# Full-width passes in the expert loop, late weights paced by the loop, half of the last sums on TensorE

## The chip, the cores and the metric

The kernel runs on one core of one Trainium2 chip. The metric is device time in microseconds (us). The median of three runs of the kernel before is 195.25 us (195.18 to 197.79). One more execution was profiled; it took 197.54 us, and all rows below are from it.

## The reference

Inputs are 1024 tokens (4 batches of 256) of width H = 256, and a context. The computation, all in f32:

```python
# attention-like part: layernorm of x, kv = ctx @ W_k.T + b_k, two einsums,
# a normalised and affine 256x256 score per batch, softmax over it
x = x + softmax(norm(((norm(x) @ kv) @ kv.T) * scale) * gamma + beta)
# mixture of experts on n = layernorm(x): 32 experts, top 4, inner width 192
logits = n @ router_w.T + router_b
rw = softmax(top4(logits)) * 1.8
routed = sum over the 4 chosen experts e of rw_e * (silu(n @ gate_e.T) * (n @ up_e.T)) @ down_e.T
shared = (silu(n @ sg.T) * (n @ su.T)) @ sd.T
out = x + routed + shared
```

Each of the 1024 tokens goes to 4 of 32 experts, so there are 4096 routed rows, about 128 per expert.

## The kernel before, in words

**Up to the routing (0 to about 57 us).** Attention, the layernorms, the router and the shared expert are computed tile by tile (8 tiles of 128 tokens). ACT squares each tile of scores with a running sum (`square`) for the variance that DVE needs (`sim_argument`). Then the top 4 of each token are turned into lists of tokens by expert: DVE and ACT make one-hot rows (`row_hot`, 32 of them, 9 on ACT), PE multiplies them (`make_lists`) after 5 of the 8 down products of the shared expert (`EARLY_DOWNS`), and DVE reads the result into indices (`gather_rows`, L1260). All activations of x after the attention are written to DRAM (`rows_d`).

**The expert loop.** There is one pass of the loop for each pair of experts, m = 0 to 15. Each expert takes a tile of 128 rows. POOL gathers the rows of a tile from DRAM by an indirect DMA (`gather`, L432; eight tiles ahead, `RING` 8) and later writes the products back to DRAM by another (`scatter`, L438). For a pair, PE does in this order: `up(m)` (gates of both experts into bank `ps_g`, ups into `ps_h`), transposes of the next pair's rows (`rows_T`, L882), and `down(m-1)` into `ps_y`. The inner width of 192 is cut into 128 and 64. In `up`, the 128-wide parts are full passes (L896), and the 64-wide rests of the two experts are put beside each other in the array, one in columns 0 to 63 and one in 64 to 127 (L900, `tile_position`). In `down`, the 128-wide part is a full pass (L930), and the rests of the two experts use array rows 0 to 63 and 64 to 127 (L932). An f32 matmul shows as two instructions in the trace; a transpose shows as one. ACT takes the silu of the gates (`silu`, L642) and copies the transposed rows (L636); DVE multiplies ups by gates (`product`, L1344) and copies the result of `down` to `y` (`evict`, L1356). `up(m)` waits for `product(m-2)` and for ACT's copies; `evict(j)` waits until `scatter(j-4)` has landed. DVE also works out, in pairs 1 to 8, the lists of rows that did not fit an expert's 128; `make_spill_lists` is PE's part of it after pair 8.

**Weights.** All weights are read by DMAs on SP's queue, in order of issue: six groups of four experts (the last two groups after the rows were written to DRAM), then experts 28 to 30 once the attention scores are read (`z_ready`), 24 to 27 after `idx_done` (`load_late`, L345 to L347), then four sets of weights for the spilled rows as their places come free (`load_spill`, L368 to L370; SP waits there for `r_dn`, the count of finished downs), with expert 31 (`LAST`) between them.

**Spilled rows.** After the loop, at most `OFTEN` = 2 pairs of tiles with spilled rows are usual; more are skipped by a branch (L993 on PE). In a pair, `spill_up` twice, transposes, `spill_down`. The trace shows two such pairs.

**The end.** When all scatters have landed, SP reads the 4096 rows back in the order of the tokens (`landing`, 4 MB, six DMAs, `CHUNKS`). DVE scales each of the 32 blocks of 128 x 256 by its weight and adds it to the residual (L1420), four dependent steps for each of the 8 tiles. Four DMAs write the output as pairs of tiles are done.

Of the kernel before, what the change touches and what calls it, by code (L numbers as in the profile page):

```python
# [49 lines left out]
CHUNKS = ((0, 1), (1, 2), (2, 4), (4, 6), (6, 7), (7, 8))  # L50
# [14 lines left out]
def build(nc, x, xT, ctxT, wkT, bk, gamma, beta, w_sh, router_b, w_gu, w_da, w_db, out):  # L65
    es = ExitStack()
    with es:
# [44 lines left out]
        ctx_sum = scratch(D + 1, B)  # L112

# [84 lines left out]
        gate = sb("gate", [P, 2 * I])  # L198
        sg = gate.rearrange("p (n i) -> p n i", n=2)
        h = sb("h", [P, 2 * I])  # L200
        hT = sb("hT", [P, 4 * P])
        y = sb("y", [P, 4, H])
        act_T = [h[:, 0:2 * I], hT[:, 0:2 * I]]
# [41 lines left out]
        y_in, final, out_done = [sem(f"y_in{n}") for n in range(len(CHUNKS))], sem("final"), sem("out_done")  # L245
# [13 lines left out]
        def w_down1(e):  # L259

            at = e % 2 * I1
            return wdb[at:at + I1, e // 2, :]

# [40 lines left out]
        def _(sp):  # L304
# [87 lines left out]
            for n, (a, b) in enumerate(CHUNKS):  # L392
                sp.dma_start(landing[:, a:b, :, :], yv[:, a:b, :, :]).then_inc(y_in[n], 16)
# [3 lines left out]
            for q in range(4):  # L397
                sp.wait_ge(final, 2 * q + 2)
                sp.dma_start(ov[:, 2 * q:2 * q + 2, :], xres[:, 2 * q:2 * q + 2, :]).then_inc(out_done, 16)
# [76 lines left out]
        def _(act):  # L476
# [122 lines left out]
            a.preload_act_table_set("silu_and_others")  # L599
            copy_xT(6)  # L600
            shared_silu(0)
# [20 lines left out]
            shared_silu(7)  # L622
            shared_copy(2)
            shared_copy(3)
            act.wait_ge(s_gu, NT)
            distances(26, 29)
            row_hot(26, 29)
            shared_copy(4)
            distances(29, 32)
            row_hot(29, 32)  # L630
            for s in range(5, NT):
                shared_copy(s)
# [5 lines left out]
            def silu(m):  # L638
# [3 lines left out]
                a.activation(gate[:, :], ps_g[m % 2][:, 0:2 * I], ACT.Silu).then_inc(m_silu, 1)  # L642
# [46 lines left out]
            a.activation(w4[:, :, :], w4[:, :, :], ACT.Exp).then_inc(wexp_done, 1)  # L689

        @block.tensor
        def _(pe):
# [192 lines left out]
            def up(m):  # L885
# [34 lines left out]
            def down(m):  # L920
# [10 lines left out]
                for n in range(2):  # L931
                    t.matmul(ps_y[n][:, 0:H], made[n * I1:(n + 1) * I1, BOTH:BOTH + P], w_down1(2 * m + n), start=False, stop=True).then_inc(r_dn, 1)  # L932
# [16 lines left out]

            def spill_pair(q):  # L950
                a, b = 2 * q, 2 * q + 1
                if q >= OFTEN:
                    rows_T(NE + a)
                    rows_T(NE + b)
# [516 lines left out]
```

## Time and profile before

| what | value |
|---|---|
| median of 3 runs | 195.25 us |
| profiled execution's own time | 197.54 us |
| its span, first to last instruction | 195.8 us |
| PE / DVE / ACT / POOL busy | 79% / 49% / 30% / 40% of the span |
| mean granted TensorE clock | 0.917 of full |
| DMA | 47.54 MB, mean 243 GB/s |

The span is the time from the first to the last instruction of the profiled execution; its own time is 1.7 us above it. The profiled execution is 2.3 us above the median of the runs. A busy share is an average over stages that have different limits. In the timelines a line holds consecutive instructions of one kind: start, length, engine, line, what is written from what, and the count.

### The profile page before, as it was taken

The numbers are of one execution on the slowest core, as the hardware profiler recorded it, in microseconds if no ns is written. First come the engines' busy times: TensorE is split into PE (matmuls) and PEld (weight loads), VectorE is DVE, ScalarE is ACT, GpSimd is POOL, SyncE is SP. The second block draws the span as 40 slices with busy tenths as digits, with TensorE's granted clock in tenths as the row PEclk, the third lists the DMA queues.
The fourth block names the chain that finished last, engine by engine and source line by source line (L and its number), as shares of the span: only waits on it lengthen the run. The fifth ranks groups of instructions, "written<-read, shape, count | busy, mean of one in ns | idle before, by whom it ended". The sixth has DMA issues, their size and how long they took to land.

```text
span 195.8 us, 3503 instructions
## 1 busy us (share of the span) xinstructions
PE 155.6 (79%) x1166; PEld 101.8 (52%) x1168; DVE 95.3 (49%) x325; ACT 58.9 (30%) x190; POOL 78.0 (40%) x92
## 2 busy tenths in 40 slices
PE   3999998999981889999999999999999899400000
PEld 1454444566530677777777777887777542100000
DVE  3388698698380011767556732222122232304994
ACT  2045876995900122221122112221222132300000
POOL 5041000000057600777877776677676353300000
PEclk9999999999997579999999999999999999975555
DMA  2899999989999994223599997999942130119961
GB/s 90 211 373 386 329 342 344 343 306 342 330 354 306 341 342 150 64 96 95 168 277 317 333 345 221 322 324 343 345 139 82 54 107 30 53 47 366 397 238 60
DMA packets 20537, 47.54 MB, mean 243 GB/s; under 512 B 3298, under 2 KB 11874, under 8 KB 19490
## 3 DMA queue, kind: packets, MB, share of 16 engines
q1 hardware_dynamic: 17058, 37.82, 58.3%
q0 software_dynamic: 3456, 9.44, 14.3%
q8 instruction: 11, 0.18, 0.4%
q14 instruction: 12, 0.10, 0.2%
HBM read 40.44 MB, written 6.82 MB: 241 GB/s over the span
## 4 chain that ended last, share of the span: by engine, by line
PE 66%; DVE 13%; DMA 8%; ACT 7%; issue 2%; POOL 2%; POOLq 1%; DVEq 0%; ACTq 0%
PE ps_g L896 9%; PE ps_h L896 9%; PE ps_y L930 7%; DVE xres L1420 7%; PE ps_y L932 5%; PE ps_g L900 5%; PE ps_x L882 5%; PE ps_h L900 5%; DMA xn<-rows_d,idx 4%; PE ps_g L916 3%; PE ps_x L746 3%; DMA y_d<-y,to 2%; ACT xn L506 2%; DMA wgu<-y_d 2%; PE ps_y L943 1%
## 5 line engine op out<-in xcount | busy, mean ns | idle before, releaser
L432 POOL DMA_INDIRECT xn<-rows_d,idx x36 | 35.1, 976 | 46.3 <-DVE idx L1260 35.6
L438 POOL DMA_INDIRECT y_d<-y,to x36 | 37.3, 1036 | 33.3 <-DVE y L1356 27.2
L1356 DVE COPY y<-ps_y 128x256 f32<-128x256 f32 x36 | 13.6, 420 | 27.5 <-PE ps_y L932 23.0
L636 ACT ACTIVATE xgT<-ps_x 128x256 f32<-128x256 f32 x36 | 12.0, 381 | 35.4 <-PE ps_x L882 33.8
L642 ACT ACTIVATE gate<-ps_g 128x384 f32<-128x384 f32 x16 | 7.9, 491 | 43.5 <-PE ps_g L900 43.5
L896 PE MATMUL ps_g<-xgT,wgu 128*128 128x128 f32 x128 | 19.4, 297 | 1.1 <-ACT xgT L636 0.6
L896 PE MATMUL ps_h<-xgT,wgu 128*128 128x128 f32 x128 | 19.5, 297 | 0.0
L896 PEld LDWEIGHTS ps_g<-xgT,wgu 128*128 128x128 f32 x128 | 16.3, 199 | 6.0 <-issue 5.2
L1420 DVE SCALAR_TENSOR_TENSOR xres<-wgu,w,xres 128x256 f32<-128x256 f32 x32 | 13.8, 482 | 8.6 <-DMA wgu<-y_d 8.2
L896 PEld LDWEIGHTS ps_h<-xgT,wgu 128*128 128x128 f32 x128 | 16.3, 199 | 2.9 <-issue 2.9
L882 PE MATMUL ps_x<-ident,xn 128*128 128x128 f32 x72 | 12.4, 294 | 5.6 <-DMA xn<-rows_d,idx 5.6
L1344 DVE TENSOR_TENSOR h<-ps_h,gate 128x384 f32<-128x384 f32 x8 | 4.5, 558 | 24.3 <-PE ps_h L900 13.5
L882 PEld LDWEIGHTS ps_x<-ident,xn 128*128 128x128 f32 x72 | 7.7, 144 | 9.2 <-issue 9.2
L1344 DVE TENSOR_TENSOR hT<-ps_h,gate 128x384 f32<-128x384 f32 x8 | 4.5, 558 | 15.5 <-issue 8.0
L900 PE MATMUL ps_g<-xgT,wgu 128*64 128x128 f32 x128 | 11.0, 295 | 0.0
L900 PE MATMUL ps_h<-xgT,wgu 128*64 128x128 f32 x128 | 10.9, 294 | 0.0
L930 PE MATMUL ps_y<-wda,hT 128*128 128x256 f32 x32 | 8.3, 382 | 0.6 <-DVE y L1356 0.6
L930 PE MATMUL ps_y<-wda,h 128*128 128x256 f32 x32 | 8.2, 380 | 0.0
L427 POOL TENSOR_TENSOR wgu<-wgu 64x256 f32<-64x256 f32 x4 | 2.9, 732 | 13.4 <-DMA wgu<-in_beta 8.5
L900 PEld LDWEIGHTS ps_g<-xgT,wgu 128*64 128x64 f32 x128 | 7.0, 141 | 2.0 <-issue 0.2
L900 PEld LDWEIGHTS ps_h<-xgT,wgu 128*64 128x64 f32 x128 | 7.0, 141 | 2.0 <-issue 0.2
L746 PE MATMUL ps_x<-wide,ones 128*128 128x512 bf16 x16 | 5.2, 495 | 3.2 <-POOL wide L418 3.2
(217 smaller groups left out, 243.9 us busy)
## 6 DMA issues: line engine op xcount, KB each, us to landing
wgu<-in_w_gu SPq DMA_DIRECT2D x6, 1536.0 KB, 13.1
wgu<-in_w_gu SPq DMA_DIRECT2D x24, 384.0 KB, 11.0
wda<-in_w_da SPq DMA_DIRECT2D x25, 128.0 KB, 10.5
wda<-in_w_da SPq DMA_DIRECT2D x6, 512.0 KB, 13.5
wgu<-y_d SPq DMA_DIRECT2D x4, 512.0 KB, 7.1
wgu<-y_d SPq DMA_DIRECT2D x2, 1024.0 KB, 7.6
wdb<-in_w_db SPq DMA_DIRECT2D x25, 64.0 KB, 11.2
wdb<-in_w_db SPq DMA_DIRECT2D x12, 128.0 KB, 14.7
```

The costliest lines, as they stand in the source:

```text
L432: g.indirect_dma_start(xg[j % RING], None, rows_d, bass.IndirectOffsetOnAxis(ap=idx[:, j:j + 1], axis=0)).then_inc(gathered[j % RING], 16)
L438: g.indirect_dma_start(y_d, bass.IndirectOffsetOnAxis(ap=to[:, j:j + 1], axis=0), y[:, j % 4, :], None).then_inc(scattered[j % 4], 16)
L636: a.activation(xgT[:, j % 2, :, :], ps_x[j % 2][:, 0:HC * P].rearrange("p (c t) -> p c t", c=HC), ACT.Copy).then_inc(r_xTc, 1)
L746: t.matmul(sim_bank(0)[:, :], ones[:, :], wide[:, :], start=True, stop=True)
L882: last = t.transpose(ps_x[j % 2][:, c * P:(c + 1) * P], xg[j % RING][:, c * P:(c + 1) * P], ident[:, :])
L896: t.matmul(bank[:, i * P:(i + 1) * P], w_up(2 * m + i, c)[:, at:at + I0], xgT[:, i, c, :], start=(c == 0), stop=(c == HC - 1))
L900: last = t.matmul(bank[i * I1:(i + 1) * I1, BOTH:BOTH + P], w_up(2 * m + i, c)[:, at + I0:at + I], xgT[:, i, c, :], start=(c == 0), stop=( ...
L930: t.matmul(ps_y[n][:, 0:H], made[:, n * P:(n + 1) * P], w_down0(j), start=True, stop=False)
L932: t.matmul(ps_y[n][:, 0:H], made[n * I1:(n + 1) * I1, BOTH:BOTH + P], w_down1(2 * m + n), start=False, stop=True).then_inc(r_dn, 1)
L1344: v.tensor_tensor(act_T[m % 2], ps_h[m % 2][:, 0:2 * I], gate[:, :], ALU.mult).then_inc(m_act, 1)
L1356: v.tensor_copy(y[:, j % 4, :], ps_y[j % 2][:, 0:H]).then_inc(r_y, 1)
L1420: ins = v.scalar_tensor_tensor(xres[:, k, :], landing[:, k, c, :], w4[:, k, c:c + 1], xres[:, k, :], ALU.mult, ALU.add)
```

## The change

**The loop's passes are all full width.** The host reorders the gate and up weights of an expert to gate (192), the up rest (64), up first part (128). The 64 gate rests and 64 up rests then form one block of 128 columns: one full-width pass block writes them into `ps_g` beside the gates. ACT takes the silu in two instructions, DVE multiplies in three. The down rests are stored with zeros in the other half of the rows (`act_T`, memset once), so that each down rest is a full 128-row pass against `wdb[:, m, :]`, which holds the rests of both experts.

**Late weights.** Experts 24 to 30 are each loaded after one more pair's gates (`m_gate`) instead of before the loop.

**Before the loop.** The variances of tiles 4 and 5 go from ACT (`square`) to DVE (`bn_stats`); `values(0)` moves up behind `one_hot(0)`; one silu goes ahead of a copy; ACT makes 6 of the one-hot rows instead of 9; `make_lists` runs after 4 shared downs instead of 5.

**Spilled rows.** The first `spill_up` goes ahead of `down(15)`, and the third ahead of the first pair's second transposes.

**The end.** The read-back is 10 DMAs (`PIECES`): the first and the last tile in halves. Tiles 1, 3, 5, 7 are summed by PE: ACT makes 16 diagonal matrices with the weights, PE accumulates `diag(w) @ rows` over the 4 routes in PSUM, and DVE adds the sum. Before that PE runs 36 matmuls whose result is not used (`IDLE_END`). DVE does the other four tiles as before.

```diff
+ON_PE = (1, 3, 5, 7)
+PIECES = ((0, 0, 2), (0, 2, 4), (1, 0, 4), (2, 0, 4), (3, 0, 4), (4, 0, 4), (5, 0, 4), (6, 0, 4), (7, 0, 2), (7, 2, 4))
+ADD_ORDER = (0, 2, 1, 4, 3, 6, 5, 7)
+IDLE_END = 36
-ROWS_ON_ACT = (13, 14, 15, 26, 27, 28, 29, 30, 31)
+ROWS_ON_ACT = (13, 14, 15, 29, 30, 31)
-EARLY_DOWNS = 5
+EARLY_DOWNS = 4
+UP0 = I0 + 2 * I1
...
-            sp.wait_ge(z_ready, NT)
-            for e in range(NEXT, LAST):
-                load_late(e)
-            sp.wait_ge(idx_done, 1)
-            for e in range(LATE, NEXT):
+            for e in range(LATE, LAST):
+                sp.wait_ge(m_gate, e - LATE + 1)
                 load_late(e)
...
             exponential(0)
-            square(4)
             exponential(1)
-            square(5)
             exponential(2)
+            exponential(3)
             square(6)
-            exponential(3)
             square(7)
...
-                a.activation(gate[:, :], ps_g[m % 2][:, 0:2 * I], ACT.Silu).then_inc(m_silu, 1)
+                a.activation(gate[:, 0:BOTH], ps_g[m % 2][:, 0:BOTH], ACT.Silu)
+                a.activation(gate[I1:2 * I1, BOTH:2 * BOTH], ps_g[m % 2][0:I1, BOTH:2 * BOTH], ACT.Silu).then_inc(m_silu, 1)
...
+            act.wait_ge(w4_ready, 1)
+            for k in ON_PE:
+                for c in range(TOPK):
+                    last = a.activation(weight_matrix(k, c), ident[:, :], ACT.Copy, scale=w4[:, k, c:c + 1])
+                last.then_inc(scales_ready, 1)
...
-                for bank, at, done in ((ps_g[n], 0, m_gate), (ps_h[n], I, m_up)):
+                for bank, to_col, at, done in ((ps_g[n], 0, 0, None), (ps_g[n], BOTH, I0, m_gate), (ps_h[n], 0, UP0, m_up)):
                     for i in range(2):
                         for c in range(HC):
-                            t.matmul(bank[:, i * P:(i + 1) * P], w_up(2 * m + i, c)[:, at:at + I0], xgT[:, i, c, :],
-                                     start=(c == 0), stop=(c == HC - 1))
-                    for c in range(HC):
-                        for i in range(2):
-                            last = t.matmul(bank[i * I1:(i + 1) * I1, BOTH:BOTH + P], w_up(2 * m + i, c)[:, at + I0:at + I],
-                                            xgT[:, i, c, :], start=(c == 0), stop=(c == HC - 1), tile_position=(0, i * I1))
-                    last.then_inc(done, 1)
+                            last = t.matmul(bank[:, to_col + i * P:to_col + (i + 1) * P], w_up(2 * m + i, c)[:, at:at + P], xgT[:, i, c, :],
+                                            start=(c == 0), stop=(c == HC - 1))
+                    if done is not None:
+                        last.then_inc(done, 1)
...
-                    t.matmul(ps_y[n][:, 0:H], made[n * I1:(n + 1) * I1, BOTH:BOTH + P], w_down1(2 * m + n), start=False, stop=True).then_inc(r_dn, 1)
+                    t.matmul(ps_y[n][:, 0:H], made[:, BOTH + n * P:BOTH + (n + 1) * P], wdb[:, m, :], start=False, stop=True).then_inc(r_dn, 1)
...
+            with pe.If(n_pairs > 0):
+                spill_up(0)
+            down(PAIRS - 1)
+            for q in range(OFTEN):
+                with pe.If(n_pairs > q):
+                    spill_up(2 * q + 1)
+                    spill_first(q)
+                    if q + 1 < OFTEN:
+                        rows_T(NE + 2 * q + 2)
+                        rows_T(NE + 2 * q + 3)
+                if q + 1 < OFTEN:
+                    with pe.If(n_pairs > q + 1):
+                        spill_up(2 * q + 2)
+                with pe.If(n_pairs > q):
+                    spill_second(q)
+                    spill_down(q)
...
+            for _ in range(IDLE_END):
+                t.matmul(ps_g[0][:, :], ones[:, :], wide[:, :], start=True, stop=True)
+            for k in ON_PE:
+                pe.wait_ge(scales_ready, ON_PE.index(k) + 1)
+                for n, (tile, c, d) in enumerate(PIECES):
+                    if tile == k:
+                        pe.wait_ge(y_in[n], 16)
+                        for a in range(c, d):
+                            last = t.matmul(sum_bank(k)[:, 0:H], weight_matrix(k, a), landing[:, k, a, :], start=(a == 0), stop=(a == TOPK - 1))
+                last.then_inc(y_summed, 1)
...
+                made, rests = act_T[m % 2], ps_g[m % 2]
+                v.tensor_tensor(made[:, 0:BOTH], ps_h[m % 2][:, 0:BOTH], gate[:, 0:BOTH], ALU.mult)
+                for i in range(2):
+                    cols = slice(BOTH + i * P, BOTH + (i + 1) * P)
+                    last = v.tensor_tensor(made[i * I1:(i + 1) * I1, cols], rests[I1:2 * I1, cols], gate[I1:2 * I1, cols], ALU.mult)
+                last.then_inc(m_act, 1)
...
+            def add_sum(k):
+                dve.wait_ge(y_summed, ON_PE.index(k) + 1)
+                v.tensor_tensor(xres[:, k, :], sum_bank(k)[:, 0:H], xres[:, k, :], ALU.add).then_inc(final, 1)
```

## Rows read from the trace of the kernel before

**Rows 1.** The page: GB/s moved, in 40 slices of 4.9 us.

```profile
GB/s 90 211 373 386 329 342 344 343 306 342 330 354 306 341 342 150 64 96 95 168 277 317 333 345 221 322 324 343 345 139 82 54 107 30 53 47 366 397 238 60
```

**Rows 2.** Chain of waits, one pair in mid loop: start us, us, what.

```profile
99.78 1.09 PE ps_g L896 x8
100.87 0.59 PE ps_g L900 x8
...
103.14 0.59 PE ps_x L882 x4
103.72 0.87 PE ps_y L930 x4
104.59 0.63 PE ps_y L932 x4
```

**Rows 3.** Timeline of PE in the same pair, windows that begin inside a block.

```profile
100.04 0.83 PE L896 MATMUL ps_g<-xgT,wgu 128*128 128x128 f32 x6
...
103.23 0.49 PE L882 MATMUL ps_x<-ident,xn 128*128 128x128 f32 x3
103.56 1.03 PE L930 MATMUL ps_y<-wda,hT 128*128 128x256 f32 x4
```

**Rows 4.** Line L896 in one block: ns of one pass, min/median/max, and first and last start.

```profile
L896 PE MATMUL ps_g<-xgT,wgu x8: 275/275/377, 99.7 to 100.6; 128*128 128x128 f32 x8
```

**Rows 5.** Chain of waits, from the first gathers to the second pair.

```profile
56.81 7.11 DMA xn<-rows_d,idx
...
65.24 2.05 PE ps_g L896 x8
...
72.53 1.16 PE ps_g L896 x8
```

**Rows 6.** Timeline of PE at the loop's start; in brackets idle before.

```profile
62.71 0.66 PE L882 MATMUL ps_x<-ident,xn 128*128 128x128 f32 x2 [4.86 <-DMA xn<-rows_d,idx]
```

**Rows 7.** Busy time by stretch: PE, PEld, DVE, ACT, POOL, then clock, DMA share, GB/s.

```profile
64.00:71.00 7.00, 6.42 (x34) 5.30 (x34) 0.00 (x0) 0.88 (x2) 2.88 (x4) 0.50 1.05 341
```

**Rows 8.** Gathers issued from 54 to 75 us, of line L432: landing.

```profile
DMA to landing us min/median/max: 6.3/6.4/7.2
```

**Rows 9.** Scatters from 78 to 90 us, of line L438: lengths and landing.

```profile
L438 POOL DMA_INDIRECT y_d<-y,to x4: 984/1004/1687, 78.8 to 85.5; - x4
...
DMA to landing us min/median/max: 2.4/2.8/3.1
```

**Rows 10.** Timeline of POOL in mid loop, a gather and the next round's gather.

```profile
98.74 0.99 POOL L432 DMA_INDIRECT xn<-rows_d,idx  x1 [0.30 <-issue]
...
103.90 0.99 POOL L432 DMA_INDIRECT xn<-rows_d,idx  x1 [0.30 <-PE ps_x L882]
```

**Rows 11.** Chain of waits after the loop.

```profile
154.99 0.42 DVE y L1356
...
168.85 0.43 DVE y L1356
...
170.83 4.22 DMA y_d<-y,to
...
175.07 3.81 DMA wgu<-y_d
...
178.98 0.49 DVE xres L1420
179.50 0.50 DVE xres L1420
```

**Rows 12.** The 32 last sums on DVE, in the timeline of DVE.

```profile
178.98 14.25 DVE L1420 SCALAR_TENSOR_TENSOR xres<-wgu,w,xres 128x256 f32<-128x256 f32 x32 [8.20 <-DMA wgu<-y_d]
```

**Rows 13.** Line L993, the branch of PE behind the spilled pairs.

```profile
L993 PEldq COMPARE_BRANCH  x1: 3385/3385/3385, 168.2 to 168.2; - x1
```

**Rows 14.** The page's costliest groups: the loop's product on DVE.

```profile
L1344 DVE TENSOR_TENSOR h<-ps_h,gate 128x384 f32<-128x384 f32 x8 | 4.5, 558 | 24.3 <-PE ps_h L900 13.5
```

**Rows 15.** Timeline of PE: passes of the same kind as the 36 idle ones.

```profile
42.61 1.24 PE L838 MATMUL ps_x<-wide,ones 128*128 128x512 bf16 x5
```

More of the change, by code:

```diff
@@ L262, in w_down1, with weight_matrix, sum_bank @@
             return wdb[at:at + I1, e // 2, :]
+        def weight_matrix(k, c):
+            at = ON_PE.index(k) * TOPK + c
+            return xnT.rearrange("p c t -> p (c t)")[:, at * P:(at + 1) * P]
+        def sum_bank(k):
+            return (ps_h[0], ps_h[1], ps_g[1], ps_g[0])[ON_PE.index(k)]
         def spill_slot(s):
@@ L391, in _ @@
             yv = y_d[0:ROUTES, :].rearrange("(p k c) h -> p k c h", p=P, c=TOPK)
-            for n, (a, b) in enumerate(CHUNKS):
-                sp.dma_start(landing[:, a:b, :, :], yv[:, a:b, :, :]).then_inc(y_in[n], 16)
+            for n, (k, c, d) in enumerate(PIECES):
+                sp.dma_start(landing[:, k, c:d, :], yv[:, k, c:d, :]).then_inc(y_in[n], 16)
             for u in range(RING):
@@ L622, in _ @@
             shared_silu(7)
+            distances(29, 32)
+            act.wait_ge(s_gu, NT)
+            row_hot(29, 32)
             shared_copy(2)
             shared_copy(3)
[L625 to L631, printed above, removed]
+            for s in range(4, NT):
                 shared_copy(s)
@@ L982, in _ @@
                     make_spill_lists()
-            down(PAIRS - 1)
             pe.wait_ge(spill_ready, 1)
             n_pairs = t.value_load(spills[0:1, 0:1], min_val=0, max_val=SPILL_PAIRS)
-            def spill_pairs(first, end):
-                for q in range(first, end):
+            with pe.If(n_pairs > 0):
[4 more added lines that the diff above has]
+                    spill_up(2 * q + 1)
+                    spill_first(q)
+                    if q + 1 < OFTEN:
[5 more added lines that the diff above has]
+                with pe.If(n_pairs > q):
+                    spill_second(q)
+                    spill_down(q)
+            with pe.If(n_pairs > OFTEN):
+                for q in range(OFTEN, SPILL_PAIRS):
                     with pe.If(n_pairs > q):
                         spill_pair(q)
-            spill_pairs(0, OFTEN)
-            with pe.If(n_pairs > OFTEN):
-                spill_pairs(OFTEN, SPILL_PAIRS)
+            for _ in range(IDLE_END):
[8 more added lines that the diff above has]
+                last.then_inc(y_summed, 1)
         @block.vector
@@ L1185, in values, with after_one_hot @@
                 v.tensor_scalar(lists3[:, half(n), :], oh3[:, half(n), :], token_weight, None, ALU.mult).then_inc(values_ready, 1)
+            def after_one_hot(n):
+                dve.wait_ge(oh_ready, n + 1)
+                values(n)
             def place_products(n):
@@ L1235, in _ @@
             top_values(6)
-            values(0)
             top_experts(6)
@@ L1274, in _ @@
                 shared_sum(s)
+            for made in act_T:
+                v.memset(made[I1:2 * I1, BOTH:BOTH + P], 0.0)
+                zeroed = v.memset(made[0:I1, BOTH + P:2 * BOTH], 0.0)
+            link(zeroed)
             def spill_starts():
@@ L1417, in _, with add_routes @@
                                         wsum[:, :].unsqueeze(2).to_broadcast([P, NT, TOPK]), ALU.mult, ALU.mult))
+            dve.sem_inc(w4_ready, 1)
             def add_route(k, c):
[L1420 to L1433 removed]
+                return v.scalar_tensor_tensor(xres[:, k, :], landing[:, k, c, :], w4[:, k, c:c + 1], xres[:, k, :], ALU.mult, ALU.add)
+            def add_routes(k):
+                for n, (tile, first, end) in enumerate(PIECES):
+                    if tile == k:
+                        dve.wait_ge(y_in[n], 16)
+                        for c in range(first, end):
+                            if c < TOPK - 1:
+                                link(add_route(k, c))
+                            else:
+                                add_route(k, c).then_inc(final, 1)
+            def add_sum(k):
+                dve.wait_ge(y_summed, ON_PE.index(k) + 1)
+                v.tensor_tensor(xres[:, k, :], sum_bank(k)[:, 0:H], xres[:, k, :], ALU.add).then_inc(final, 1)
+            for k in ADD_ORDER:
+                if k in ON_PE:
+                    add_sum(k)
+                else:
+                    add_routes(k)
 def kernel(x, ctx_512, L0_xattn_W_k, L0_xattn_b_k, L0_xattn_ln_gamma, L0_xattn_ln_beta, L0_ffn_router_w,
```

79 lines of the change are left out of this document (40 added, 39 removed).

## Prediction

> **What bounds the kernel now.** I read the chain of waits in order of time; it has four stretches. Up to 57 us engines alternate. From 57 to 72.5 us PE waits for gathers and then computes slowly. From 72.53 to 154.99 us it is PE without a gap, fifteen equal rounds of 5.44 us and one piece of 0.9 us for the spill lists, which is what remains of the 82.46 [rows 2, 5, 11]. From 168.85 us on, where the last down is done, it is DMA and DVE [rows 11, 12]. The change touches all four.
>
> **The loop's round.** In a round the chain shows 1.09 us for 8 full passes and 0.59 us for 8 tiled ones, that twice, then transposes 0.59, four wide passes of the downs 0.87 and four tiled ones 0.63: 5.44 us [rows 2]. But inside a block a full pass starts every 0.111 us: in a window that begins inside a block, 6 passes last 0.83 us, of which the last takes 0.275, so (0.83 - 0.275) / 5 [rows 3, 4]. Eight of them need 0.89 us, not 1.09. Where two kinds of full-width passes meet, no start is late: three transposes from 103.23 last 0.49, so they step by 0.11 too, the last starts at 103.45, and the first down at 103.56 [rows 3]. So the time lost lies where tiled and full passes meet, six times in a round. Wide passes have twice the columns and take 0.87 / 4 = 0.22 each [rows 2]. After the change a round has 24 narrow full passes (2.67), 4 transposes (0.44) and 8 wide ones (1.74): **4.85 us**, I use 4.84, 0.60 less.
> The row of the tiled downs, 0.63 us for four passes, against 0.87 for full ones, says that tiles themselves do save here: 0.24 us, included in the 0.60 [rows 2]. The Trainium skill, TensorEngine Tiling (Array Packing), Theoretical Speedup, gives up to 2x for two tiles, which speaks against giving them up; the same page, Key Properties, says "Mode switching requires drain". By the first rule alone a round would be 6.07 us, by both it is the one above; the trace agrees with both, and the late starts outweigh the gain.
>
> **What could take the loop's gain back: POOL.** A round of two gathers and two scatters takes POOL 103.90 - 98.74 = 5.16 us when it never waits [rows 10]. That hid under 5.44, and does not under 4.84. A scatter was once 0.7 us longer, 1687 ns [rows 9], and I count two such. POOL falls behind by 0.32 us a round and 1.6 once, less the 0.9 us of the spill lists, 4.9 us by pair 13. Gathers run four pairs ahead: one issued a scatter's time before round m's scatters must land 7.1 us after those start (1.5 rounds less the two transposes), and the second of a round is issued 1.3 us ahead; its landing takes between 2.8 us on a free DMA [rows 9] and 6.4 on one with a long queue [rows 8], and I take 5. That allows 3.4 us. The last two rounds have no gathers, so POOL catches up. PE loses 4.9 - 3.4, **1.3 us** rounded down for the lighter DMA at the end; bounds 0 and 4.9. DVE gets three products for one of 0.56 us [rows 14]; by the width that is about 0.4 + 0.2 + 0.2, done some 4 us before `down` needs it, and ACT's second silu ends before the ups do. The cover is the round between `up(m)` and `down(m)`. Fifteen rounds: 15 x 0.60 - 1.3 = **7.6 us less**.
>
> **The loop's start.** The second gather is issued at 56.81 and lands after 7.1 us [rows 5]; scatters on a free DMA land in 2.8 [rows 9]. The cause is the weights in front. Groups 4 and 5 (2.4 MB each) and the rows (1 MB) were issued from 40.9 us on; at some 335 GB/s [rows 1] these 5.8 MB last until about 58.5. Behind them the late weights now follow at once (341 GB/s until 71, [rows 7]); paced, they don't. So the queue runs dry near 58.7, the first two gathers land near 60 and 60.7, PE transposes at 60.4 instead of 62.71 [rows 6] and starts `up(0)` at 62.2 instead of 65.24 [rows 5]: 3.0 us. A gather earlier by the head's gain (below) would not change this, for the DMA has no gap there.
> PE idled 4.86 us before 62.71 [rows 6], and from 64 to 71 the granted clock was 0.50, the 1.2 GHz level [rows 7]: the gates' 8 passes took 2.05 us and not 1.09 [rows 2, 5]. With `EARLY_DOWNS` 4 one more shared down (1.4 us) stands behind `make_lists`, and PE ends near 58.9; the idle time is about 1.5 us, with short transposes until 62.2. I take it that the clock stays at 2.4 GHz: From `up(0)`'s start to `up(1)`'s it is now 7.3 us [rows 5]; at full clock the 24 passes take 2.8, and the transposes and the wait for ACT's copies of them 1.2: 4.0, another 3.3 less. **6.3 us less** up to the second pair, 66.2 for 72.53. The late loads now run beside pairs 0 to 6, a stretch in which the DMA moved 64 to 168 GB/s [rows 1]: hidden; each is needed four to nine rounds later. On SP's queue all spill loads stand behind them. The last late one issues with pair 6's gates, near 92 us, the first spill load did at 95: no delay, and the spill loads end by about 140 again, before their use near 150.
>
> **The head.** Two squares leave ACT ahead of a sum for which DVE idles, and two statistics enter DVE's gap: a small gain. DVE's three more one-hot rows and ACT's earlier ones, ahead of two shared copies, cost about as much as the moved `values(0)` and silu give. An operation on a tile is 0.3 to 0.5 us, so I bound the head by -1 and +0.5 us. All of it ends in the first gathers, where the full DMA queue hides it: 0 of its own.
>
> **After the loop.** From the last eviction in the loop to the last spill's is 13.86 us [rows 11]. `spill_up(0)` ahead of `down(15)` fills a wait of 0.6; but `spill_up(2)` then waits for ACT's copies, and tiled and full passes meet more often (about six times by 0.1 to 0.2 us). I take **0.4 us more**, bounds -0.6 and +1.5.
> **The end.** The last scatter landed 4.22 us after its issue [rows 11], others in 2.8 [rows 9]. Nothing in the change aims at this; from 0 to 1.5 us less, I take **0.7**. Then 32 sums last 14.25 us on DVE, with 8.20 of waiting before [rows 12]. The 4.2 MB arrive at 366 to 397 GB/s [rows 1], first tile at 178.9 [rows 11], the last by 188.5. DVE now has 16 dependent sums of 0.52 [rows 11] and four additions of about 0.5, 10.3 us, so arrival is the limit. After the last half tile: two f32 products on PE (four passes, 0.87 [rows 2]), an addition (0.5), and the output (2.6 us from DVE's last end at 193.2 to 195.8). 188.5 + 0.9 + 0.5 + 0.5 for the semaphores and DVE's queue + 2.6 = 193.0: **2.8 us less**. PE must be ready: the branch takes 3.4 us from 168.2 [rows 13]; five passes like the 36 idle ones take 1.24 us with the last one's tail, 0.22 each [rows 15], so 36 take 7.9 and end near 180 in this frame; tile 1 arrives at 180.4. At the lower clock it would be some 187 and cost about 3. ACT's 16 copies (half a loop copy's width, some 0.3 each, 4.5 us) run from 170.5 under the read-back.
>
> **The sum.** -6.3 - 7.6 + 0.4 - 0.7 - 2.8 = -17.0. On the profiled execution's own 197.54 us this gives 180.5; the median of the runs was 2.3 lower, and the same step from 195.25 gives **178.3 us**.
>
> **Rivals.**
> 1. Clock falls at the loop's start (idle is shorter, yet before `up(0)` PE has little work): +3.3, 181.6. Chance 0.22.
> 2. POOL binds from the third round on, because landings of 6 to 7 us return [rows 8]: +3.6, 181.9. Chance 0.15.
> 3. The late starts are not from mixing widths but belong to every block: the round keeps 3 x 1.09 + 0.59 + 2 x 0.87 = 5.60, POOL never binds, 178.3 + 15 x 0.76 - 1.3 = 188.4. Against it is the join of transposes and downs [rows 3]. Chance 0.06.
> 4. **Slower than before:** tiles halve the time and full passes for the rests double it, with late starts kept: round 5.44 + 0.63 = 6.07, over 16 rounds 178.3 + 16 x 1.23 - 1.3 = 196.7. It decides above a round of about 5.98. Against it: 0.87 for four full wide passes beside 0.63 [rows 2]. This is the first rule of the tiling page taken alone. Chance 0.02.
> 5. The end: PE's idle passes last beyond the arrival, +3, 181.3. Chance 0.10.
> My forecast has 0.45.
>
> **Range.** Low: scatter 0.8, POOL 1.3, loop's start 0.8, tail 1.0 less: 174.4. High: rivals 1 and 2 together and the tail, 178.3 + 3.3 + 3.6 + 1.1 = 186.3. I give 174.5 to 186.0. About 2% (3.9 us) is what a measurement here can tell from no change; only rivals 3 and 4 come near: faster 0.95, same 0.04, slower 0.01.
>
> **What would show it.** Rounds of 4.84 in PE's chain, 5.16 late in the loop with PE waiting for gathers; `up(0)` starting at 62 at clock 1.0; ten or so us between the first and last sums with DVE waiting for DMA and PE. I am wrong if rounds stay above 5.2 throughout, if spill weights arrive after PE reaches them, or if DVE's last sum waits for PE and not for the DMA.

## The result and the profile after

The median of ten runs of the changed kernel is 189.8 us (185.54 to 191.2), that of the kernel before, beside it, 197.26 us (195.18 to 197.95). The runs of the changed kernel lie in two groups, four of twelve (with the profiled ones) at 185.5 to 186.8 us and eight at 189.7 to 191.2, and why they do is half of what follows. In the list of the runs the four quick ones stand first and the eight others all behind them, so they don't count as twelve independent draws. The ratio compares the quicker group with before: 0.946, with a 95% interval of 0.9395 to 0.9531; the two medians alone give 0.962. The change is faster, as forecast, but 189.8 lies above the forecast's 178.3 and above its range of 174.5 to 186.0.

The profiled execution took 186.78 us, of the quicker group; its forecast was 180.5. Its page: the span, then the granted clock in tenths and the GB/s, in slices of 4.6 us.

```profile
span 185.0 us, 3451 instructions
...
PEclk9999999999999759999999999999999999978999
...
GB/s 82 235 357 391 299 358 353 307 336 330 330 311 328 155 114 140 146 237 213 214 213 250 290 300 353 354 368 357 348 349 331 150 98 19 64 60 261 342 379 153
```

After the thirteenth slice the rate falls from 328 to 155 and 114: the late weights are no longer in front, where [rows 1] kept 341 and 342 for two slices more. The clock still falls there, to 7 and 5.

PE's timeline at the loop's start (start us, us, instructions; in brackets the idle time before), and one line on the first gathers, how long after their issue they landed:

```profile
49.98 0.70 PE L790 MATMUL ps_g<-wda,hT 128*128 128x256 f32 x2 [1.12 <-ACT hT L554]
...
62.13 0.66 PE L895 MATMUL ps_x<-ident,xn 128*128 128x128 f32 x2 [2.96 <-DMA xn<-rows_d,idx]
...
64.33 3.75 PE L909 MATMUL ps_g<-xgT,wgu 128*128 128x128 f32 x16 [0.52 <-issue]
...
70.45 2.05 PE L909 MATMUL ps_g<-xgT,wgu 128*128 128x128 f32 x16 [0.59 <-ACT xgT L643]
```

```profile
DMA to landing us min/median/max: 6.8/6.8/6.8
```

Against [rows 5, 6] the first transposes come 0.58 us earlier, `up(0)` 0.91 and `up(1)` 2.08. Forecast were 6.3. The first 16 of `up(0)`'s 24 passes last 3.75 us, at the 1.2 GHz level (granted clock 0.50 from 64 to 68 us); in mid loop they last 1.78, as the chain of waits shows for one round:

```profile
80.40 1.78 PE ps_g L909 x16
82.18 0.89 PE ps_h L909 x8
83.08 0.44 PE ps_x L895 x4
83.51 0.87 PE ps_y L940 x4
84.38 0.86 PE ps_y L942 x4
```

This is the 4.84 of the forecast, against the 5.44 of [rows 2]. The first line of the timeline above, an idle 1.12 us ahead of 49.98, looks harmless; the experiments speak against that. The chain after the loop:

```profile
145.40 1.43 PE ps_g L926 x16
...
149.58 0.81 DVEq L1467
...
151.32 0.33 PE ps_h L963
...
160.48 0.43 DVE y L1421
...
162.45 3.77 DMA y_d<-y,to
...
169.00 8.95 DMA wgu<-y_d
...
178.09 3.88 PE ps_g L1028 x16
182.00 0.42 DVE xres L1500
```

From the end of `down(14)`, the last down in the loop's rounds (145.40), to the last spill eviction (160.48) it is 15.08 us, where [rows 11] had 13.86; the last scatter lands after 3.77 for 4.22; and from that eviction to the span's end it is 24.52 us for 26.95. The change in the span, part by part:

| part | forecast | profiled |
|---|---|---|
| up to `up(1)` | -6.3 | -2.1 |
| 15 rounds and spill lists (82.46 to 74.95) | -7.6 | -7.5 |
| tail | +0.4 | +1.2 |
| last scatter | -0.7 | -0.45 |
| end | -2.8 | -2.0 |
| sum | -17.0 | -10.8 |

The 11.5 us between 178.3 and 189.8 are these 6.2, then 3.0 by which the median of the runs lies above this execution, and 2.3 by which the forecast had put it below one: ten runs of the kernel before have their median at 197.26, only 0.3 under its profiled 197.54, and not at the 195.25 of three.

### The profile page after: what moved, and what is told of

Its sections match the earlier page's. It is cut to its first block, busy times and chain, and to the rows that moved or that the text cites. A ratio compares the mean times of both kernels' runs of the same rounds, so it can differ in the third digit from the quotient of the medians.

```text
span 185.0 us, 3451 instructions
## 1 busy us (share of the span) xinstructions
PE 164.1 (89%) x1105; PEld 119.3 (64%) x1108; DVE 101.8 (55%) x357; ACT 66.1 (36%) x212; POOL 77.8 (42%) x92
## 4 chain that ended last, share of the span: by engine, by line
PE 61%; DMA 13%; POOL 7%; ACT 7%; issue 5%; DVE 2%; SPq 1%; DVEq 1%; POOLq 1%; ACTq 0%
PE ps_g L909 13%; DMA xn<-rows_d,idx 7%; PE ps_y L940 6%; PE ps_h L909 6%; PE ps_y L942 6%; DMA wgu<-y_d 5%; PE ps_x L895 4%; POOL xn L444 3%; PE ps_x L759 3%; POOL y_d L450 3%; PE ps_g L752 2%; PE ps_g L926 2%; PE ps_g L1028 2%; DMA y_d<-y,to 2%; SPq L405 1%
## 5 line engine op out<-in xcount | busy, mean ns | idle before, releaser
L909 PE MATMUL ps_g<-xgT,wgu 128*128 128x128 f32 x256 | 33.2, 285 | 1.1 <-ACT xgT L643 0.6
L909 PEld LDWEIGHTS ps_g<-xgT,wgu 128*128 128x128 f32 x256 | 32.5, 200 | 2.4 <-issue 0.9
L649 ACT ACTIVATE gate<-ps_g 128x256 f32<-128x256 f32 x16 | 6.1, 383 | 49.3 <-PE ps_g L909 49.3
L643 ACT ACTIVATE xgT<-ps_x 128x256 f32<-128x256 f32 x36 | 12.2, 381 | 13.5 <-PE ps_x L895 13.4
L1486 DVE SCALAR_TENSOR_TENSOR xres<-wgu,w,xres 128x256 f32<-128x256 f32 x16 | 7.8, 485 | 11.0 <-DMA wgu<-y_d 10.6
L1403 DVE TENSOR_TENSOR h<-ps_h,gate 128x256 f32<-128x256 f32 x8 | 3.4, 424 | 17.1 <-PE ps_h L909 15.3
L1021 PE MATMUL ps_g<-wide,ones 128*128 128x512 bf16 x35 | 9.4, 437 | 3.0 <-issue 3.0
L1021 PEld LDWEIGHTS ps_g<-wide,ones 128*128 128x128 bf16 x36 | 3.9, 110 | 8.5 <-issue 5.4
L1403 DVE TENSOR_TENSOR hT<-ps_h,gate 128x256 f32<-128x256 f32 x8 | 3.4, 424 | 9.7 <-PE ps_h L909 9.7
L942 PE MATMUL ps_y<-wdb,h 128*128 128x256 f32 x32 | 8.2, 379 | 0.0
L942 PE MATMUL ps_y<-wdb,hT 128*128 128x256 f32 x32 | 8.2, 379 | 0.0
## 6 DMA issues: line engine op xcount, KB each, us to landing
wdb<-in_w_db SPq DMA_DIRECT2D x12, 128.0 KB, 14.5
```

The costliest lines, as they stand in the source:

```text
L643: a.activation(xgT[:, j % 2, :, :], ps_x[j % 2][:, 0:HC * P].rearrange("p (c t) -> p c t", c=HC), ACT.Copy).then_inc(r_xTc, 1)
L909: last = t.matmul(bank[:, to_col + i * P:to_col + (i + 1) * P], w_up(2 * m + i, c)[:, at:at + P], xgT[:, i, c, :], start=(c == 0), stop=(c ...
L942: t.matmul(ps_y[n][:, 0:H], made[:, BOTH + n * P:BOTH + (n + 1) * P], wdb[:, m, :], start=False, stop=True).then_inc(r_dn, 1)
L1021: t.matmul(ps_g[0][:, :], ones[:, :], wide[:, :], start=True, stop=True)
L1403: v.tensor_tensor(made[:, 0:BOTH], ps_h[m % 2][:, 0:BOTH], gate[:, 0:BOTH], ALU.mult)
L1486: return v.scalar_tensor_tensor(xres[:, k, :], landing[:, k, c, :], w4[:, k, c:c + 1], xres[:, k, :], ALU.mult, ALU.add)
```

## The experiments

All times are set against runs of the kernel before on the same chip. Ratios are given with their 95% intervals; 0.001 of it is 0.2 us.

**e1_warm**: idle passes while PE waits for the gathers.

```diff
             pe.wait_ge(idx_read, 1)
+            stay_warm(14)
             rows_T(0)
+            stay_warm(2)
             pe.wait_ge(rank_read, 2)
             rows_T(1)
+            stay_warm(3)
```

> The changed kernel, with idle matmuls (128 rows by 512 columns, into the free bank ps_h[1]) on the tensor engine while it waits for the gathers: 14 ahead of the transposes of expert 0's rows, 2 ahead of expert 1's, 3 ahead of the first up block. Theory A (the clock is the missing part of the loop's start): the granted clock stays at its full level from 57 us to the second up block; the first up block takes about 3 us in place of 5.1, the second starts about 2.3 us earlier after the first transposes, and the whole is 184.0 to 185.5 us where the changed kernel takes 186.5; runs near 190 us are gone too if they come from a clock that fell at the start. Theory B (the second up block waits for something else, its gathered rows or ACT's copies): the clock is full but the second up block starts within 0.5 us of where it did, and the time stays within 0.5 us. Theory C: the idle matmuls end after the gathers land, and the start moves 1 to 2 us later.

Measured: 185.62 and 186.22 us, and 192.67 and 192.35. PE's timeline in the first of these:

```profile
59.93 2.97 PE L984 MATMUL ps_h<-wide,ones 128*128 128x512 bf16 x13 [0.16 <-issue]
...
64.83 2.02 PE L909 MATMUL ps_g<-xgT,wgu 128*128 128x128 f32 x16
...
68.77 2.05 PE L909 MATMUL ps_g<-xgT,wgu 128*128 128x128 f32 x16 [0.59 <-ACT xgT L643]
```

The clock stays up, and from `up(0)` to `up(1)` it is 3.94 us and not 6.12: theory A's price of the clock, 2.2 us, holds (the forecast's 4.0 for this stretch too). Its time does not quite: 1.2 of the 2.2 us show in the span (183.8), for in this execution the gathers were issued 0.6 us later than in the changed kernel's, and both quick runs lie just above its 184.0 to 185.5. And the second group of runs is still there, with granted clocks of 0.945 and 0.937 over the whole run: what makes it is not the fall at the gathers, which the idle passes prevent.

**e2_tiled**: the loop's widths alone undone (the diff shown before, backwards, in `up`, `down`, silu, product and the order of the weights).

> The changed kernel with only the widths of the loop's passes undone: rests of gate and of up tiled in blocks of 64 rows as before, the down rests on 64 rows, one silu of 384 columns, one product. Paced weights, spill order and the end's sums stay. Theory A (each change of a tile's size in the array costs a drain, 0.6 us in a round of six changes): the round is 5.44 us again, and the kernel takes 7.6 us more than the changed one (194 where that takes 186.5). Theory B (the rounds became shorter because the late weights no longer collide with gathers and scatters): the round stays under 5.0 us and the time moves by less than 3 us.

Measured: 194.81 us, ratio 0.986 (0.979 to 0.993), 7.9 us above the changed kernel's 0.946. Its chain has the old round:

```profile
85.69 1.09 PE ps_g L908 x8
86.78 0.59 PE ps_g L912 x8
...
89.63 0.86 PE ps_y L942 x4
```

From `up(1)` to the first spill block it is 82.35 us (69.31 to 151.66), in the changed kernel 74.88 (70.45 to 145.33). Theory A: the loop's gain comes from the widths, 7.5 us, and not from the paced weights. (The edit undoes all widths at once; that the time is lost at the joins is read from [rows 2 to 4], not tried by itself.)

**e3_group5_later** and **e4_dve_sums**: the last resident group asked for later; the end's sums back on DVE.

```diff
             for g in range(BEFORE_ROWS, LATE // GROUP):
+                if g == LATE // GROUP - 1:
+                    for u in range(4):
+                        sp.wait_ge(gathered[u], 16)
                 load_group(g)
```

> The changed kernel, where the last group of the resident weights (experts 20 to 23, first needed in round 10) is asked for only when the first four gathers have landed. Theory A (the gathers wait behind weights that are still queued at the 16 DMA engines): the queue is empty when the gathers are issued at 55.2 us, they land 2.5 to 3.5 us after they are issued in place of 5.9, the first transposes start at 58.5 to 59.7 us in place of 62.1, the clock has no time to fall, and the whole takes 4 to 6 us less than the changed kernel. Theory B (a gather of this size takes 5 to 6 us by itself): first transposes within 0.7 us of 62.1 and no gain. Theory C: the group arrives after round 10 asks for it or slows the gathers of the first rounds, and the loop loses what the start gains.

> The changed kernel with only its end undone: six chunks are read back, the vector engine alone multiplies and adds all eight token tiles, there are no weight matrices, no sums on the tensor engine and no idle matmuls. Theory A (the end's gain comes from the sums on the tensor engine): from the last spill eviction to the end 26.5 to 27 us in place of 24.5, the whole 2.0 to 2.5 us longer. Theory B (the end is set by the read-back and not by the sums): the same within 0.5 us. Theory C (ten pieces issued one by one cost more than the sums save): 0.5 to 1 us faster.

Measured: e3 189.77 us (188.91 to 191.07), ratio 0.964; e4 189.17 and 189.88 us at a clock of 0.92, and 192.19 and 192.39 at 0.88 (its PE is idle at the end, so all its clocks are lower). Quick group against quick group, e4 lies some 3 us above the changed kernel, on the side of its theory A, but from two runs; e8 prices the end better. e3 did not gain what was asked of it, and answered a larger question. Busy time by stretch in e3 (the stretch, its length, then PE, PEld, DVE, ACT, POOL, clock, DMA share, GB/s), then PE's timeline:

```profile
48.00:50.00 2.00, 0.88 (x4) 0.30 (x2) 2.00 (x14) 1.65 (x8) 0.00 (x0) 1.00 0.90 342
50.00:51.00 1.00, 1.00 (x5) 0.62 (x5) 0.65 (x4) 0.00 (x0) 0.00 (x0) 0.80 1.00 379
51.00:54.00 3.00, 3.00 (x16) 1.60 (x15) 0.00 (x0) 0.45 (x3) 0.00 (x0) 0.50 0.38 85
```

```profile
49.38 0.70 PE L793 MATMUL ps_g<-wda,hT 128*128 128x256 f32 x2 [1.12 <-ACT hT L557]
...
55.77 1.22 PE L794 MATMUL ps_y<-wdb,hT 64*128 64x256 f32 x2
...
64.46 1.11 PE L898 MATMUL ps_x<-ident,xn 128*128 128x128 f32 x4
```

PE idles 1.12 us before 49.38, the clock falls to 0.50 by 51, and the rest of the shared part runs at that level: two passes of a down take 1.22 us and not 0.70, and PE comes to the gathered rows at 64.46. The gathers had landed after 3.1 us, at about 59.2. So e3's theory A was right on the landing and void on the time, since PE was late in its turn. All four runs of e3 have a clock of 0.934 to 0.936, as seven of the eight upper runs of the changed kernel (0.934 to 0.946); the lower four have 0.972 to 0.982. (The eighth, 190.38 us, has 0.973 and isn't explained by this.) e4's profiled execution, of 192.39 us, shows the same fall: 0.75 from 50 to 51 us, 0.50 behind it.

**e6_copies_first**: the wait removed. The change had put ACT's last row masks ahead of the copies of shared tiles 2 and 3, and PE's down of tile 2 waits for the copy.

```diff
-            distances(29, 32)
-            act.wait_ge(s_gu, NT)
-            row_hot(29, 32)
             shared_copy(2)
             shared_copy(3)
+            distances(29, 32)
+            act.wait_ge(s_gu, NT)
+            row_hot(29, 32)
```

> The changed kernel with one order on ACT undone: the copies of shared tiles 2 and 3 stand ahead of its last three row masks, as before the change. Where its runs fell near 190 us, the trace of two other variants shows half clock from 51 us on, right after a wait of 1.12 us on the tensor engine for these copies, and the shared part then ends at 64.5 us in place of 59.2. Theory A (that wait lets the clock fall in most executions): the wait is gone, no run shows the long half clock, and all runs lie at 185 to 187 us, so that the median falls from 189.8 to about 186. Theory B (the clock falls there for another reason): some runs stay near 190 us. Theory C: the masks now come late and the gathers are issued up to 1 us later, for 1 us more than the better runs of the changed kernel.

Measured: six runs of 185.84 to 187.35 us, clocks 0.971 to 0.981, median 186.74. The second group is gone: theory A. What the timeline and the stretches show of the start:

```profile
48.00:50.00 2.00, 2.00 (x10) 1.24 (x10) 2.00 (x13) 1.44 (x6) 0.00 (x0) 1.00 0.93 387
```

```profile
60.24 0.41 PE L895 MATMUL ps_x<-ident,xn 128*128 128x128 f32 x2 [2.80 <-DMA xn<-rows_d,idx]
...
62.43 3.75 PE L909 MATMUL ps_g<-xgT,wgu 128*128 128x128 f32 x16 [0.52 <-issue]
...
69.13 2.05 PE L909 MATMUL ps_g<-xgT,wgu 128*128 128x128 f32 x16 [0.58 <-ACT xgT L643]
```

The gathers are issued at 53.49 us and not 55.22, so theory C has the wrong sign. They land as much earlier, and the first transposes come 1.9 us earlier, but the clock falls all the same after 2.80 us of idleness, so that `up(0)` to `up(1)` takes 6.70 us: less than a microsecond and a half is left of it at `up(1)`.

**e13_after_again** and **e14_fill**: is it idleness, or only that the copies are late? e14 keeps ACT's order and fills PE's wait.

```diff
             for s in range(EARLY_DOWNS):
+                if s == 2:
+                    pe.wait_ge(s_mul, 7)
+                    for _ in range(5):
+                        t.matmul(ps_g[0][:, :], ones[:, :], wide[:, :], start=True, stop=True)
                 shared_down(s)
```

> The changed kernel itself, unedited, beside the other two. If the clock falls at 51 us in most of its executions by itself, its runs lie again in two groups, near 186 and near 190 us, with a mean granted clock of about 0.97 to 0.98 and of about 0.935; if the first group belonged to one chip, it is gone here.

> The changed kernel, with its order on ACT as it is, and five idle matmuls (128 rows by 512 columns, into ps_g[0], free by then) on the tensor engine where it waits 1.12 us for the copy of tile 2, ahead of that tile's down block. The copies come as late as in the changed kernel; only the idleness is gone. Theory A (the idle microsecond before 50 us is what lets the clock fall at 51 us): all runs near 186 us with a clock of 0.97 or more. Theory B (removing the wait helped e6_copies_first by shifting the shared part, not by keeping the tensor engine busy): two groups of runs as in e13_after_again.

Measured: e14 six runs of 185.34 to 187.36 us with clocks of 0.971 to 0.981; e13 five of 185.55 to 187.92 (0.972 to 0.982) and one of 189.93 (0.936). In e14's timeline the fill stands where the wait was (one of its five passes is missing from the records), and tile 2's down is as late as in the changed kernel (49.98):

```profile
48.76 1.03 PE L882 MATMUL ps_g<-wide,ones 128*128 128x512 bf16 x4
49.82 0.70 PE L790 MATMUL ps_g<-wda,hT 128*128 128x256 f32 x2
```

On this chip the fall was rare, one in six, so e14 against e13 alone proves little. Taken together: the kernel itself, with the bare wait, has a clock near 0.935 in 8 of 18 runs; with the wait filled or removed (e14, e6) 0 of 12 do, and none of the 30 of e7 and e9 to e12, which lack it too (0.962 or more). At a chance of 8 in 18, 12 runs without a fall would come once in a thousand times, but at e13's 1 in 6 once in nine, and twelve of the 18 came in two blocks, four quick and eight slow. The firmest count is on one chip, that of e1 to e4: these four have the bare wait, and 8 of their 16 runs have the lower clock; the kernel before, which has no such wait, has none in 7 there (0.915 to 0.923), nor in the 33 beside the later runs (0.914 to 0.925). So the wait's idleness is the likely cause; it isn't shown, since chips differ, the kernel before differs in more, and four of six traces with the wait have no fall. The Trainium skill, TensorE: Matmul & The Clock Gate, in the section on the clock gate, says that the clock's rise comes at another point from run to run of one kernel; here it is the fall that comes in some runs only, which that sentence doesn't cover.

**e7_copies_group5**: e6 and e3 together, so that PE is there when the gathers land.

> As e6_copies_first, and experts 20 to 23 are asked for only when the first four gathers have landed. In e3_group5_later the gathers landed at 58.8 and 60.1 us, but the tensor engine worked at half clock and was not free for them before 64.5. Theory A (behind the clock, the weights in the queue are what makes the gathers late): the first transposes at 59 to 60 us, up(1) at 65.5 to 67 where the changed kernel has 70.45, with full clock at the start; in time 2 to 4.5 us less than e6_copies_first, the upper end if POOL does not become the bound of the rounds earlier, the lower end if it does. Theory B (POOL's rate of issues sets the end of the loop): the loop starts 4 us earlier but ends less than 1 us earlier. Theory C (the clock falls nevertheless): the same as e6_copies_first within 1 us.

Measured: median 181.1 us, ratio 0.919 (0.914 to 0.923), 5.6 us below e6, which ran beside it. Landing of the first gathers, PE's timeline, and the stretch:

```profile
DMA to landing us min/median/max: 2.8/2.8/2.9
```

```profile
57.58 0.89 PE L898 MATMUL ps_x<-ident,xn 128*128 128x128 f32 x4
58.99 2.02 PE L912 MATMUL ps_g<-xgT,wgu 128*128 128x128 f32 x16 [0.52 <-issue]
...
62.93 2.05 PE L912 MATMUL ps_g<-xgT,wgu 128*128 128x128 f32 x16 [0.59 <-ACT xgT L646]
...
66.94 0.44 PE L898 MATMUL ps_x<-ident,xn 128*128 128x128 f32 x2 [0.84 <-DMA xn<-rows_d,idx]
```

```profile
54.00:60.00 6.00, 5.44 (x27) 3.10 (x26) 3.73 (x12) 1.57 (x6) 4.65 (x5) 1.00 0.31 89
```

A gather lands 2.8 us after its issue where 6.8 passed in the changed kernel, `up(0)` starts 3.44 us earlier than in e6, the clock holds, and the stretch to `up(1)` takes 3.94 for 6.70, another 2.76. Of these 6.2 us 5.9 arrive in the span (184.1 to 178.2). Theories B and C fall, and my 2 to 4.5 was too cautious: POOL takes nothing extra, for from `up(1)` to the last down of the loop it is 75.6 us in both.

**e8_end_dve, e9_order, e10_no_idle, e11_group5_paced**: four single edits on e7.

> e7_copies_group5 with its end undone: six chunks read back, the vector engine alone sums all eight tiles, no matrices of weights, no idle matmuls. e4_dve_sums made the same edit but shared the disturbed clock of the start, so it could not price it. Theory A (the sums on the tensor engine are worth what the profile says, 24.5 us from the last eviction to the end against 26.95 before, less 0.45 of the scatter): 1.5 to 2.5 us longer than e7_copies_group5. Theory B (the read-back sets the end, the sums hardly matter): within 0.6 us of it.

> e7_copies_group5 with the order of the spill pairs on the tensor engine undone: down(15) ahead of the first spill block, and each pair's two blocks, transposes and down block one after the other as before. Theory A (the new order costs, since the tail went from 13.86 to 15.08 us; but 0.4 of that are the full-width rests of the last two down blocks and 0.8 the order with its branches): 0.4 to 1.2 us shorter. Theory B (the order gains what it is made for, the wait for silu and product of the first pair, and the tail grew for other reasons): 0.5 to 1.5 us longer.

> e7_copies_group5 without the 36 idle matmuls ahead of the sums. Theory A (they hold the clock for the sums): the granted clock is at half level when the tiles land, eight passes take 3.8 us in place of 1.95 and the last sixteen up to 7.8 in place of 3.9, so that the end comes 2 to 4 us later. Theory B (they are hidden and change nothing, since the vector engine's own tiles and the read-back set the time): within 0.6 us.

> e6_copies_first with experts 20 to 23 loaded one by one, paced by the first four rounds like the late ones, in place of in one burst after the fourth gather. In e7_copies_group5 the burst made the sixth gather land 6.3 us after its issue and cost one wait of 0.84 us on the tensor engine. Theory A: that wait is gone, 0.5 to 1.2 us less than e7_copies_group5. Theory B (POOL sets the pace of the rounds soon after and takes it back): within 0.4 us. Theory C: the loads now meet the gathers of several rounds and each becomes later: up to 1 us more.

Measured, ratio to before, and difference to e7's 0.919. e7 ran on another chip, beside other runs of the kernel before; the interval of such a difference is about 1.3 us to either side:

| run | median us | ratio (95%) | to e7, us |
|---|---|---|---|
| e8_end_dve | 182.61 | 0.928 (0.923 to 0.933) | +1.9 |
| e9_order | 179.64 | 0.913 (0.908 to 0.918) | -1.2 |
| e10_no_idle | 182.15 | 0.926 (0.921 to 0.930) | +1.3 |
| e11_group5_paced | 180.27 | 0.916 (0.910 to 0.920) | -0.6 |

e8: theory A. In its chain the sums on DVE begin 3.9 us after the read's start and end at 178.96, 2.6 us ahead of the span's end:

```profile
160.80 3.81 DMA wgu<-y_d
164.71 0.49 DVE xres L1474
...
178.48 0.48 DVE xres L1474
```

From the last eviction (154.69) to the end it is 26.9 us, in e7 24.85; 0.4 of it is a slower scatter. The sums on PE, with the ten pieces and the idle passes that belong to them, are worth 1.7 to 1.9 us.

e9: the span shows what the ratio can only suggest. The old order runs both blocks in one stretch of the chain:

```profile
139.76 1.10 PE ps_y L943 x4
...
141.73 2.76 PE ps_g L929 x32
...
153.31 0.43 DVE y L1419
```

From the loop's last down (139.17) to the last eviction it is 14.1 us, in e7 14.8 (138.53 to 153.35). Theory A, at 0.7 us. But its span is 178.7 for e7's 178.2, since gathers made its loop 1.1 us longer; that the whole is faster than e7 isn't settled.

e10: theory A missed; theory B has the size nearly right and not the reason. The first sums run at half clock (16 passes in 5.35 us, clock 0.61 in the stretch), but the chip raises it under them, and the last sixteen are quick:

```profile
168.51 5.35 PE ps_h L1031 x16
173.86 3.62 PE ps_g L1031 x16
```

From the last eviction to the end it is 25.5 us for 24.85, 0.3 more once the scatter is set aside. The idle passes are worth under the 2 to 4 us of theory A; the 1.3 us of the ratio is at its own margin.

e11: theory B in the trace. From `up(1)` to the loop's last down block it is 75.54 us (63.50 to 139.04), in e7 75.54 (62.93 to 138.47).

**e12_best**: e6, e9 and e11 together.

> The changed kernel with the three findings together: the copies of tiles 2 and 3 first on ACT, experts 20 to 23 paced one by one by the first rounds, and the order of the spill pairs of before. If the parts add up (0.6 us of e11_group5_paced and 1.2 us of e9_order against e7_copies_group5, which stood at 0.9187 of before): a ratio to before of 0.908 to 0.913, about 179 us. If the pace of POOL takes part of it back: 0.915 to 0.919.

Measured: 180.05 us (178.88 to 180.9), ratio 0.913 (0.909 to 0.916). It beats both kernels: the one before by 17 us, the changed one, e13's 0.947 beside it, by 3.4% of before's time. It equals e9 (0.913), so the pacing adds nothing that shows, and the two together make it likely that the old order of the spill pairs is a gain in the whole and not in the tail alone.

## Why the prediction was wrong

**The loop's round: right.** 4.84 forecast and 4.84 in the chain, 0.60 less a round; e2 gives the same 7.5 us back by the widths alone. The cost lies, by the reading of [rows 2 to 4], where widths change, six times a round. The Trainium skill, TensorEngine Tiling (Array Packing), Key Properties, says that a change of tiling mode drains TensorE; the runs agree and put 0.60 us on six such changes, net of what tiles save.

**POOL: right in size.** The chain from 109.77 on goes through POOL's issues back to back and ends in a gather:

```profile
109.77 0.99 POOL y_d L450
...
121.38 0.99 POOL xn L444
...
122.67 5.80 DMA xn<-rows_d,idx
...
128.52 0.44 PE ps_x L895 x2
```

Of the 74.95 us of this stretch 72.6 are rounds and 0.9 the spill lists, which leaves PE's loss at about 1.4 us; 1.3 was forecast. (Two scatters of 0.7 are 1.4 and not the 1.6 of that sum; the 1.3 was rounded by as much.) Rival 2 did not come, and e7 shows that starting 6 us earlier doesn't bring it.

**The loop's start: the step that failed, 4.2 of the 6.2 us.** Two terms failed, by 2.1 us each. The first is the gathers, 3.0 us, of which 0.91 came. "So the queue runs dry near 58.7": it did not, the last group's last load landed at 62.12. A DMA here lands as 16 shares, which the trace has as events of its semaphore, and counts with the last. The first gather's 16 come in from 60.06 to 61.99 us, with weights still moving; in e7, with the queue empty, from 56.32 to 56.63. I had put the landing at 60, where the first share came, and it is the last that counts. The single share is late too: the first one's completion packet had ended 0.83 us before its event, in e7 0.32. The Trainium skill, DMA: Bandwidth & Descriptors, Queues, rings and completion order, says that a semaphore's increment lands only after every earlier write of that DMA engine, across its queues. These 0.83 and 0.32 agree with it, and I had not weighed it. With the last group out of the queue (e7), `up(0)` starts 3.44 us ahead of e6 and 6.25 ahead of the kernel before.
The second is "I take it that the clock stays at 2.4 GHz", 3.3 us, of which 1.2 came (7.29 to 6.12 us, both at half clock: the fuller passes gain even there). Rival 1, at 0.22, was the case. Its price was those 3.3, and e1 and e7 measure 2.2 and 2.8. I had put PE's idle time ahead of the gathers at 1.5 us; it was 2.96, because the gathers came late: the two failed together.

**The head: called nothing, and it was the other half.** "DVE's three more one-hot rows and ACT's earlier ones, ahead of two shared copies, cost about as much as [they] give", all hidden by the DMA queue. In time to the first gather this nearly held (55.33 to 55.22), but only because 1.7 us of gain were used up (e6 issues at 53.49). And the queue hides none of it: "A gather earlier by the head's gain (below) would not change this" is refuted by e6, whose first transposes come 1.9 us earlier with the same weights in the queue. ACT's masks also put 1.12 us of idleness on PE, which is no cost by itself, and after which the clock fell, in 8 of the kernel's 18 runs, for some 3 to 4 us each time; these runs are the 3.0 us between the profiled execution and the median, and that the idleness brought them is likely and not shown. I had asked what each moved operation costs its own engine and the path, not who waits for what stands behind it, which is the copy of tile 2, nor what PE's clock does then.

**The tail: mis-sized, +1.2 for +0.4, inside its bounds.** 0.7 of it is the new order (e9): DVE's value load and branch stand ahead of the first spill product (149.58, 0.81 us and more, in the chain after), and more changes of width, which is argued, not shown. The rest stays open; the full-width rests of `down(15)` (0.88 for 0.63) can be 0.2 of it.

**The end: mis-sized, -2.4 for -3.5.** The scatter gave 0.45 and not 0.7, and the sums 2.0 and not 2.8, of which e8 confirms 1.7 to 1.9. The missing 0.8 lies in the read-back. I let its last piece land 13.4 us after the last scatter; by its semaphore it took 14.28 (166.22 to 180.50). From there to the span's end it is 4.54 us, and 4.5 was summed, though it is made up otherwise: tile 5 landed at 177.95, tile 7 at 179.86 and 180.50, and PE does both in one stretch of sixteen passes from 178.09, so that it comes to the last half about 0.5 us late. The ten pieces may themselves be the delay: in the twelve traces with them the read takes 14.2 to 15.2 us, with six chunks 12.7 (before), 13.1 (e8) and 14.5 (e4). No run changes the pieces alone. Rival 5 did not come.

## What to carry to other kernels

A wait of TensorE of a microsecond that costs nothing on the path can come ahead of a fall of its clock that costs three or four, and then only in some runs: where runs fall in two groups, compare the granted clock of each and look for PE's last idle time ahead of the fall. Before moving a step up a queue, name who waits for the step that it passes. A small transfer on the critical path wants an empty DMA queue, not a shorter one: delaying 2.4 MB that nobody needed for ten rounds was worth 5.6 us (e7 against e6), more than half of the 10.6 that the whole change brought in its quicker runs. Finer pieces of a transfer are not free either: look at when the last one lands.

## What the hardware showed that I had not expected

- The same wait of PE, 1.12 us, stands in the profiled executions whose clock fell at 51 us (e3, e4) and in those where it did not (the changed kernel, e1, e2, e13). It begins at 48.2 to 48.3 us in the first two and at 48.9 to 49.5 in the others; six traces don't say whether that matters. Once fallen, the clock stayed at 0.50 from 54 to 64 us in e3, though PE was busy without a gap.
- The 16 shares of the first gather come in over 1.9 us in the changed kernel, 0.8 in e6 and 0.6 in the kernel before, all with weights still arriving, and over 0.3 us in e7, with the queue empty.
- Under the sums at the end PE's clock rose again while they ran: 16 passes of 5.35 us, then 16 of 3.62 (e10).
